# A mixture-of-experts block on one core: the shared up products one step ahead, the down products one step sooner

## The edit

TensorE's order in a tile becomes: up 0; step 0: expert, up 1, expert; steps 1 to 6: up j + 1, expert, down j - 1, expert; step 7: down 6, expert, down 7, expert. ScalarE and VectorE follow with their work on each up product. On ScalarE the output rows 0 and 1 of a tile come before the last step's second expert and rows 2 and 3 after it; the roundings of the next tile's h come two before the last step's first expert and two behind it.

```diff
--- before.py
+++ after.py
@@ tensor @@
             def tile(k):
 
+                up(k, 0)
                 for j in range(SJ):
-                    up(k, j)
+                    if 1 <= j < SJ - 1:
+                        up(k, j + 1)
+                    if j == SJ - 1:
+                        down(k, SJ - 2)
                     todo = list(experts_in(k, j))
                     for e in todo[:1]:
                         expert(e)
-                    if j >= 2:
-                        down(k, j - 2)
-                    for e in todo[1:2]:
+                    if j == 0:
+                        up(k, 1)
+                    elif j < SJ - 1:
+                        down(k, j - 1)
+                    else:
+                        down(k, SJ - 1)
+                    for e in todo[1:]:
                         expert(e)
-                    if j == SJ - 1:
-                        down(k, SJ - 2)
-                    for e in todo[2:]:
-                        expert(e)
-                down(k, SJ - 1)
@@ scalar @@
+                relu_read(k, 0)
+                s_round(k, 0)
                 for j in range(SJ):
-                    relu_read(k, j)
-                    s_round(k, j)
+                    if 1 <= j < SJ - 1:
+                        relu_read(k, j + 1)
+                        s_round(k, j + 1)
                     todo = list(experts_in(k, j))
-                    next_hi(0)
+                    next_hi(0, 1)
                     for e in todo[:1]:
                         expert(e)
-                    next_hi(1)
-                    for e in todo[1:2]:
+                    if j == 0:
+                        relu_read(k, 1)
+                        s_round(k, 1)
+                    next_hi(2, 3)
+                    if j == SJ - 1 and k < NT - 1:
+                        yout_row(k, 0)
+                        yout_row(k, 1)
+                    for e in todo[1:]:
                         expert(e)
...
                     if k == NT - 1 and j >= SJ - 2:
                         o_norm(j - (SJ - 2))
                 if k < NT - 1:
-                    for s in range(ST):
-                        yout_row(k, s)
+                    yout_row(k, 2)
+                    yout_row(k, 3)
```

More of the change, by code:

```diff
@@ L2536, in next_rest @@
                             h_rest(k + 1, c)
+                squared(k, 0)
+                s_rest(k, 0)
                 for j in range(SJ):
-                    squared(k, j)
-                    s_rest(k, j)
+                    if 1 <= j < SJ - 1:
+                        squared(k, j + 1)
+                        s_rest(k, j + 1)
                     todo = list(experts_in(k, j))
@@ L2545, in tile @@
                             index_gather(e)
-                    next_rest(0)
+                    next_rest(0, 1)
                     for e in todo[:1]:
                         expert(e)
-                    next_rest(1)
-                    for e in todo[1:2]:
+                    if j == 0:
+                        squared(k, 1)
+                        s_rest(k, 1)
+                    next_rest(2, 3)
+                    for e in todo[1:]:
                         expert(e)
[L2552 to L2555, removed]
                     if k == NT - 1 and j >= SJ - 3:
```

## What the kernel has to compute

```python
idx, wts = _router(x, gate_w, e_bias)      # 6 of 64 experts per token
shared = _relu2(x @ shared_up_w.T) @ shared_down_w.T      # 512 -> 1024 -> 512
routed = _moe(x, idx, wts, w1, w2)         # per expert 512 -> 256 -> 512, up to 128 tokens
return shared + routed                      # relu2(h) = relu(h) squared
```

## The kernel as it stood

| | us |
|---|---|
| median of 3 runs | 1183.99 |
| lowest and highest run | 1182.39 and 1191.05 |
| span of the profiled execution | 1180.3 |

### Profiler output for the unedited kernel

The page is one execution under the profiler, slowest core; times in us unless marked ns, Lnnn a source line. Parts: engine busy times, 40 slices in busy tenths (PEclk is TensorE's granted clock), DMA queues, the critical chain, the costliest instruction groups (busy, mean ns, idle before and its releaser), DMA issues.

```text
span 1180.3 us, 16570 instructions
## 1 busy us (share of the span) xinstructions
PE 1097.5 (93%) x5320; PEld 822.7 (70%) x5320; DVE 834.6 (71%) x1951; ACT 735.6 (62%) x1277; POOL 343.4 (29%) x326
## 2 busy tenths in 40 slices
PE   5989999999999969999999899999999998999893
PEld 3556657475665625888887688888877887888761
DVE  4699999899999978989988644454444444444384
ACT  2676988989899896642322455665565555556253
POOL 2021332323241322200000154424334443433355
PEclk9999999999999987999999999999999999999898
DMA  8423365463635559974351499799989988997799
GB/s 320 178 61 76 61 160 123 117 142 72 143 83 120 121 141 238 279 260 152 87 179 40 147 256 248 212 279 246 243 230 266 236 226 268 241 251 188 177 321 355
DMA packets 89767, 222.55 MB, mean 189 GB/s; under 512 B 11344, under 2 KB 11472, under 8 KB 87248
## 3 DMA queue, kind: packets, MB, share of 16 engines
q1 hardware_dynamic: 60720, 156.98, 38.0%
q0 software_dynamic: 28960, 64.50, 29.6%
HBM read 145.93 MB, written 59.28 MB: 174 GB/s over the span
## 4 chain that ended last, share of the span: by engine, by line
PE 49%; DMA 17%; ACT 7%; DVE 7%; issue 7%; POOL 2%; POOLq 0%; ACTq 0%; DVEq 0%
DMA ysh<-k_sb,mixf 10%; PE bank L890 6%; PE bank L709 4%; PE bank L658 4%; PE bank L711 4%; PE bank L710 4%; DMA xres<-in_x 3%; PE bank L727 3%; PE bank L728 3%; PE bank L729 3%; PE bank L558 3%; PE bank L640 2%; PE bank L628 2%; DMA xnd<-h,mixf 2%; PE bank L630 2%
## 5 line engine op out<-in xcount | busy, mean ns | idle before, releaser
L1751 POOL DMA_INDIRECT ysh<-k_sb,mixf x64 | 111.9, 1749 | 204.9 <-DMA ysh<-k_sb,mixf 104.2
L640 PE MATMUL bank<-mix_ring,weights 128*128 128x512 f32 x288 | 126.0, 593 | 1.9 <-DVE mix_ring L1863 1.9
L658 PE MATMUL bank<-weights,rw 128*128 128x512 f32 x256 | 117.0, 613 | 5.5 <-ACT sr L1004 5.5
L1247 ACT ACTIVATE k_sb<-bank 128x512 f32<-128x512 f32 x64 | 38.2, 598 | 123.8 <-PE bank L711 121.4
L1727 POOL DMA_INDIRECT xres<-h,mixf x48 | 51.1, 1064 | 218.1 <-DVE mixf L2494 207.5
L2508 DVE TENSOR_TENSOR run_max<-run_max 128x256 f32<-128x256 f32 x64 | 27.2, 425 | 113.9 <-ACT e_split L1546 113.7
L709 PE MATMUL bank<-h_high,ffn_w 128*128 128x512 f32 x256 | 103.6, 405 | 1.4 <-ACT k_sb L1247 1.4
L2514 DVE TENSOR_TENSOR wkv_split<-wkv,xnd_split 128x1024 fp32r<-128x1024 f32 x48 | 58.9, 1227 | 62.3 <-ACT xnd_split L1554 61.1
L640 PEld LDWEIGHTS bank<-mix_ring,weights 128*128 128x128 f32 x288 | 54.5, 190 | 68.1 <-issue 64.6
L727 PE MATMUL bank<-ffn_w,s_split 128*128 128x512 f32 x256 | 101.3, 396 | 0.0
L711 PE MATMUL bank<-h_high,ffn_w 128*128 128x512 f32 x256 | 101.2, 395 | 0.0
(11 more groups left out here) (254 smaller groups left out, 2763.3 us busy)
## 6 DMA issues: line engine op xcount, KB each, us to landing
wkv<-in_w SPq DMA_DIRECT2D x96, 512.0 KB
state<-in_w SPq DMA_DIRECT2D x32, 512.0 KB
wkv<-recur POOLq DMA_DIRECT2D x62, 256.0 KB, 4.0
h<-xres SPq DMA_DIRECT2D x8, 1024.0 KB, 4.4
xin<-h SPq DMA_DIRECT2D x8, 1024.0 KB, 7.0
xin<-in_x SPq DMA_DIRECT2D x7, 1024.0 KB, 10.7
xres<-in_x POOLq DMA_DIRECT2D x7, 1024.0 KB, 11.9
x<-xres SPq DMA_DIRECT2D x7, 1024.0 KB, 5.6
```

Of the source, the lines that this page charges most:

```text
L640: mm = pe.matmul(bank[:, d, :], W(j)[:, ck, d * P:(d + 1) * P], mix_slot(4 * j + ck), start=(ck == 0), stop=(ck == CK - 1))
L658: mm = pe.matmul(odd[:, s, :], rw[:, ck, s * P:(s + 1) * P], W(3)[:, ck, :], start=(ck == 0), stop=(ck == CK - 1))
L1751: pool.indirect_dma_start(t["ysh"], bass.IndirectOffsetOnAxis(ap=scatter_token[:, e % IB:e % IB + 1], axis=0), e_out[q], None, compute_op= ...
```

## Forecast, written ahead of the run

TensorE and the serial scatter-adds were taken to run neck and neck, the scatters binding after the change: 686.0 + 409.3, landing 4.8 later at 1100.1, plus 64.0 gives span 1164.1, plus 3.7 gives 1167.8 us; range 1160 to 1182.

## Measured

New time over old: 0.9897, so faster.

The kernel before took 1185.20 us (median of 16 runs, 1178.73 to 1191.05), the changed one 1174.94 us (16 runs, 1163.85 to 1185.78). The ratio is 0.9897, 95% interval 0.9873 to 0.9920: faster by about 1%. The profiled execution of the changed kernel took 1178.01 us with a span of 1176.3, so 1.7 us lie around it, not the 3.7 of the forecast; it is one of the slower ones, and its steps have to be compared with the forecast's span of 1164.1. In its code the lines of the experts have moved by up to ten: the scatter is L1759 (L1751 before), w2's remainder L2522 (L2514), the reading of the expert's result L1565 (L1562), the statistics of the tail L2583 (L2573).

What follows compares the result with a forecast made beforehand.

Steps and rivals of the forecast that it cites:

- Adjacent pairs: TensorE's seven waits before second products of experts without shared work between them, 6.8 us waiting for w2, would go.
- the last two experts, the clock: TensorE's 3.2 us wait between the last two experts goes, all but about 0.6; the half clock after it, 2.6 us, goes.
- Start: Two shared blocks before the first expert delay it 5.5 us; first scatter from 680.50 to 686.0.
- The scatter chain: GpSimd's serial scatter-adds, the deciding term: 409.3 us from first to last scatter, the last at 1095.3, landed at 1100.1.
- Waits for gathers: TensorE's ten transpose waits for gathered rows, 10.6 us, would go if the gathers come in time.
- Rival 2: Scatter chain runs at 6.8 us per expert from the twelfth on, less slack between scatters; time 1180, no change; chance 0.18.
- Rival 1: Scatters keep TensorE's pace, cycles of 6.38 us, so the products bind; time 1164.5; chance 0.14.
- Rival 3: Slower: weight queue never empties, every scatter shares with it, 7.5 us cycles from the twelfth on; time 1218; chance 0.08.
- Rival 4: TensorE idles longer before the sums, loses its clock; last identity products about 2.6 us longer; 1170 to 1173; chance 0.10.
- The rule on queues: DMA engines alternate between queue rows with work, so scatters need weight-queue gaps; a stage about 5% shorter has fewer.
- The end: Tail from all scatters landed to the end: 64.0 us, third tile's statistics waiting for a load; about 3 us TensorE gain idle.
- Edits costed at nothing: Moved ScalarE and VectorE work taken as 0; output copies, if uncovered, 1.0 us in each of four tiles, 4.2.

Runs made afterwards that it cites:

- experiment 6: Kernel before the change, with odd experts' scatters going to a second table that the output leaves out: 1172.13 us, ratio 0.9913.
- experiment 1: Changed kernel, with odd experts' scatters going to a second table that the output leaves out, so each waits for the scatter two before: 1161.13 us, ratio 0.9831.
- experiment 7: experiment 6 with VectorE's remainder of w2 over 512 of 1024 columns, both low products reading that half: 1167.27 us, ratio 0.9849.
- experiment 2: Changed kernel, single table, loading only a quarter of each w1 from the fifth expert on: 1164.22 us, ratio 0.9853.
- experiment 3: Changed kernel, with each chunk load of the next h tile cut to a quarter of its bytes: 1159.06 us, ratio 0.9817.
- experiment 4: Changed kernel, all bytes loaded, but h chunks behind every third expert instead of four in a row: median 1170.19 us, ratio 0.9895.
- experiment 5: Changed kernel, next h tile loaded in eight parts of 128 KB over twelve experts, all bytes moved: 1164.46 us, ratio 0.9847.
- experiment 10: Changed kernel, tail's accumulating loads wait for the second and third plain loads, the second also behind the second tile's factors: 1183.18 us, ratio 1.0012.
- experiment 8: experiment 1 with ScalarE's four output copies of a tile back behind the last expert: 1161.92 us, ratio 0.9811.
- experiment 9: Changed kernel, tail's first accumulating load waits for the third plain load, the second for the first: 1193.12 us, ratio 1.0092.

## Looking back

### Why the prediction was right or wrong

*The outcome.* Faster by over 1% was the likeliest, and 1174.94 is in the range of 1160 to 1182; it is 7 us above the forecast of 1167.8. The gain was forecast as 16.2 us and measured as 10.3. Against the profiled execution the forecast is off by more, a span of 1164.1 for 1176.3. That the median came out nearer is in part luck, since the runs are of very different lengths, and the forecast knew of one kind only.

*Adjacent pairs, the last two experts, the clock: right.* 6.8 us and all but 0.4 of 3.2 us are gone, and with them the half clock at 1099. The sum of these terms was 6.8 + 3.2 + 2.6 - 0.6 = 12.0; experiments 6 and 1 give 11.0 for the whole change when the scatters don't bind. The releaser was rightly read as the w2 chain (experiment 7).

*Start: right, the last microsecond by luck.* First scatter at 687.06, forecast 686.0. In the nine profiled kernels with the new order it lies between 682.20 and 688.32 (mean 685.4), in the three with the old order at 680.33 to 681.69 (mean 680.8): 4.6 us later on average, for 5.5.

*The scatter chain: the mis-sized term.* This is the step that failed: 12 x 6.38 + 12 x 6.8 + 36 x 6.46 + 3 x 6.18 = 409.3 us. It measured 1108.16 - 687.06 = 421.1, 11.8 more. The first twelve took 76.3 (76.6 forecast) and the last three 17.7 (18.5). The 48 between took 1090.44 - 763.32 = 327.1, so 6.81 each, where 6.55 on average were forecast. The twelve cycles of the experts behind which a chunk is loaded (14 to 17, 30 to 33, 46 to 49) average 7.09, for 6.8, and give 3.5 of the miss; the 36 plain ones average 6.72, for 6.46, and give 9.5.

Both rates were misread. 6.8 was read off by expert number and not by time. In the kernel before, the scatter of expert 13 and the first and last load of the first four chunks stand at:
```profile
770.90 1.80 POOL L1751 DMA_INDIRECT ysh<-k_sb,mixf  x1 [5.13 <-DMA ysh<-k_sb,mixf]
...
771.74 0.38 SPq L390 DMA_DIRECT2D xin<-ht  x1
...
789.27 0.43 SPq L390 DMA_DIRECT2D xin<-ht  x1
```
The scatters beside them are those at 770.90, 780.66 and 790.06, with cycles of 9.76 and 9.40, which I had put down to the bunches of weight loads. The stretch of 6.64, 790.06 to 816.61, begins as the last chunk load is issued; the stretch of 6.81 lies beside its loads, but leaves out the cycle of 9.77 ahead of it. Which share of these long cycles was the chunks' and which the bunches' no run separates in the kernel before. And 6.46 was read between experts 19 and 26, where the trail was near 16 and no longer growing, as a pace that holds everywhere. I treated the trail as something that grows evenly, a little in every cycle. What it does instead is stand and then rise by a pitch, in or behind the chunk stretches, with cycles of up to 9, since a cycle of about 6.3 us has no slack under a pitch of 6.38. At a trail of 16 the transposes wait for gathers, so TensorE itself falls behind by 6.5 us.

*Waits for gathers: wrong by the forecast's own mark* ("if transposes still wait by over 3 us"). 10.6 us of gain were entered with the condition "if the gathers come in time"; 4.1 came. This did not matter to the end by itself, since the scatters bound it.

*Rival 2 describes the profiled execution better than the forecast does.* It had 6.8 per expert from the twelfth on, the last scatter at 1107.5 and the end at 1176.3, with gathers late again; measured were 6.81, 1108.16 and 1176.3. That its end and the profiled span are both 1176.3 is chance. What keeps the median below its 1180 is that not every run goes that way: the runs reach from 1163.85, the forecast's own region, to 1185.78. That the shorter runs are those with fewer or later steps is inferred: the profiled runs of experiments 1, 2, 3, 4 and 5 have none, none, none, one and two late ones, at spans of 1159.2, 1162.2, 1155.3, 1162.8 and 1170.7, and part of these differences is the start (683.24 us for the first scatter in experiment 3, 688.32 in experiment 2). Its reason, that less slack was left between the scatters, is not borne out: by ratios the chain costs 9.8 us before and 10.6 after, which these runs can't tell apart. In sum, the change is worth about 11 us by itself, and the 10.3 measured (1185.20 - 1174.94) are nearly that.

*Rival 1* (the products bind, 1164.5) is what experiment 1 shows: third statistics at 1115.95, where the rival had 1117.5, and 1161.13 us. *Rival 3* had 7.5 us in every cycle; only single cycles reach that. *Rival 4's* wait and half clock are there, 11.5 us and 0.53, and they cost TensorE 2.0 us, near the 2.6 it named, but off the path: the statistics on VectorE are later still. In experiment 10 such a half clock did lie on the path. The half clock at 1099 in the kernel before followed a wait of 3.2 us for VectorE; the 11.5 us are the long DMA wait that the rival spoke of.

*The rule on queues.* In the steady stretch the changed kernel has a DMA share of 0.93, for 0.91 before. The Trainium skill, "DMA: Bandwidth & Descriptors", section "Queues, rings and completion order", with its turns between queue rows that have work, had been weighed as speaking against the change. Experiments 2 and 3 agree with it: the chain's cycle fell to 6.37 and 6.36 us when other rows had less to move, with the scatters untouched. They would come out so too if all transfers merely shared the bandwidth; nothing here tells the two apart.

*The end: right in length.* 63.3 us from the last landing, forecast 64.0, with the third statistics waiting for the same load. The products did end well before the sums; TensorE's idle time there is 11.5 us, not about 3, since the sums came 13 us later than forecast.

*Edits costed at nothing: right* for the output copies (experiment 8); the others leave no new wait of over 0.2 us in the stage of the experts. Ahead of the first second product TensorE waits 1.5 us for ScalarE's reading of a transpose, where it waited 1.4 us for gathered rows before.

### What to carry to other kernels

When a stall is taken from the engine in front, look for a chain that runs neck and neck with it and price that chain in its worst stretch, not by its average: here twelve loads decided whether it kept step. Take the worst stretch by time, from the transfers that run beside it, and compare the chain's own cycle (flight and next issue) with the pitch: with about 6.3 us against 6.38 it can lose ground and hardly win it back. If it can fall behind by a whole step and not return, its cost depends on when it slips, and the time of a single run says little; compare many, and find the gain of the edit by itself by freeing the chain in both kernels. Before adding a wait to a queue, list what stands behind it in that queue.

### What the runs showed of the hardware

The trail of the serial scatter-adds stands for long at 3.8, at about 10 and at about 16 us, a pitch apart, in the six kernels of this case whose chain slipped (the kernel before goes from 3.8 to 16 without a stand between, and experiment 4 gets no further than 10), and passes through the values between within four to ten experts. The highest has a reason in the chain that ended last: the scatter at 1010.49 is followed by a gather that lands 6.60 us after 1012.38, and the transposes start at 1019.02, so at this trail TensorE waits for the gather behind the scatter and the trail can't grow further. Why it stands at about 10 stays open, also in experiment 4, where the median landing there is 5.4 us and would leave some room to catch up; at values a pitch apart a scatter meets TensorE's weight loads in the same phase, which may be the reason and was not tried.

A scatter-add of 128 rows takes 5.6 us from issue to landing (median) beside weight loads at 254 GB/s, and 6.5, up to 8.2, at 286 GB/s.

The two accumulating loads of 1 MB in the tail take 16.2 and 23.4 us in the changed kernel, and still 14.6 and 13.9 when issued one behind the other (experiment 10), 13.2 and 9.3 in experiment 9. The first plain load of 1 MB takes 5.8 us.

The releaser that the view named for the wait of an adjacent pair's second product was the wrong one (`e_split`), a tile that is written in that same microsecond, but for the next expert; making the suspected operation shorter settled it.
